# A transformer layer on eight cores: row blocks transposed by VectorE from a blocked layout in DRAM, x2 normalised during attention

## The chip, the cores and the metric

One Trainium2 chip, all eight cores, each with two of the 16 sequences (4,096 tokens). The cores exchange nothing. The time is the device time of the slowest core, in microseconds (us).

## The reference

```python
h = rmsnorm(x, g_attn)                        # per token, 1,024 features
x = x + gla(h, Wq, Wk, Wv, Wg, Wo)            # gated linear attention, 16 heads of 64
h = rmsnorm(x, g_ffn)                         # this x is "x2" below
x = x + (silu(h @ w1) * (h @ w2)) @ w3        # d_ff 2736
x = layernorm(x_in + x)                       # "y1" below
logits = groups of 16 tokens @ controller     # then max over the group
out  = expert layer routed by logits          # f1, bias, relu, f2, scatter
y = layernorm(y1 + out)
```

## The kernel before

Every engine runs a program written out by hand; semaphores are the only order between them. Tokens come in blocks of 128 (NS = 32 blocks, "row blocks") and tiles of 512 (NT = 8 tiles of four blocks). A tensor is stored either with tokens on the partitions ("rows") or with features on the partitions; the matmuls that contract over features want the second, so row blocks are transposed.

**Phase A, attention.** 37 slots. Slot s projects for block s, runs the recurrence for block s-4 and the output projection for block w = s-5. TensorE (PE) starts a slot with the gate projection `WG`, later transposes the next normalised x block (`xtr`, from XN, line 311). VectorE (DVE) writes XN (`xnorm`, line 829), and after `amask` and `state` copies the transposed block out of PSUM (`hevict`), then adds the attention output to x: `x2half(0)` and `x2half(1)` (line 945) make x2. The gate projection of the next slot waits for `x2half(1)`. GpSimd (POOL) makes xs = x2 + x; SyncE (SP) stores x2 and xs in DRAM (x2d, xsd). Slots 32 to 36 have no projections; in them TensorE already computes the first 11 column chunks of the feed-forward layer.

**Phase B, feed forward.** Tile t has 22 chunks mc of 128 columns: two groups of 8 matmuls (w1, line 570, and w2, line 576), `silu` on ScalarE (ACT), `umul` on DVE (line 1034); the second matmul group of a chunk waits for the `umul` two chunks back (one back in tile 0). Then the W3 stage: four row blocks, a = 0 to 3, of 44 matmuls each (line 648), after which DVE adds xs (ZB, line 1100) and normalises: Y1, stored in y1d. During chunks 12 to 21 the four x2 blocks of the next tile are loaded back (X2L), squared by ACT (`hsq`), scaled by DVE (`hnorm`), transposed by PE (`h2transpose`, line 542) and copied out times the gain by DVE (`h2evict`, line 1013). Y1 blocks are transposed by PE out of SBUF (`y1tr`, line 591): two in the W3 stage, two in chunks 2 and 5 of the next tile; `logits` (chunk 8) and `route` (chunk 9) need all four. The x2 blocks of tile 0 go the same way during slots 28 to 31 (`x2norm`, `x2evict`).

POOL also issues big casting transfers on its own DMA queue (q0; SP's is q1): w1 and w2 are staged as bf16 in DRAM in slots 6 to 17, and in tiles 0 to 3 it stages f1 and f2, 2 MB each per tile (`f1stage`, `f2stage`), behind four `hinv` (the inverse root of the mean square) that wait for the squares of chunks 12 to 18.

**Phase C** routes: selections by matmul, f1, f2 and the scatter, then the last layernorm.

Of the kernel before, what the change touches and what calls it, by code (L numbers as in the profile page):

```python
# [48 lines left out]
def build_nc():  # L49
# [29 lines left out]
    def sb_in(stack):  # L79
# [74 lines left out]
    SL = [sbt("SL%d" % i, [128, TW], BF16) for i in range(2)]  # L154
# [63 lines left out]
        "d_w12_0 d_w12_1 d_w12_2 d_w12_3 d_w12_4 d_w12_5 d_w3 d_wst d_x2e "  # L218
        "d_x2l0 d_x2l1 d_xsl0 d_xsl1 d_y10 d_y11 "
        "v_pad s_bss g_bra g_br v_hn v_h2 p_h2 p_w1 p_w2 p_w3 s_silu v_u v_z v_bst v_bag g_rsa g_rs g_wt v_y1 "  # L220
        "p_y1t v_y1t p_lg v_lg v_gm v_pm p_pt v_pt "
# [77 lines left out]
    def tensor_A(e):  # L299
# [4 lines left out]
        def xtr(n):  # L304
            e.wait_ge(S["v_xn"] if n < NS else S["v_hn"], n % NS + 1)
            if n > 0:
                e.wait_ge(S["v_ht"], min(n, NS))
            if n > NS:
                e.wait_ge(S["v_h2"], n - NS)
# [3 lines left out]
            i.then_inc(S["p_x"] if n < NS else S["p_h2"], 1)  # L313
# [4 lines left out]
        for s in range(NSLOT):  # L318
# [185 lines left out]
            if s < NS:  # L504
                if gl:
                    e.wait_ge(S["v_kT"], 2 * m + 2)
                xtr(s + 4)
# [25 lines left out]
    def h2transpose(e, n):  # L533
        bank = PKB[6]
        e.wait_ge(S["v_hn"], n + 1)
        y = 4 * (n // 4 - 1)
        if n > 0:
            e.wait_ge(S["v_h2"], n)
        if y > 0:
            e.wait_ge(S["v_y1t"], y)  # L540
        for kc in range(NKC):
            i = e.transpose(bank[:, kc * 128:(kc + 1) * 128], HN[n % 2][:, kc * 128:(kc + 1) * 128],
                            CN["ident"][:, :])
        i.then_inc(S["p_h2"], 1)

    def w12(e, t, mc):
# [4 lines left out]
        if t == 0:  # L551
            e.wait_ge(S["d_w12_%d" % (mc // 4)], 48 if mc // 4 == 5 else 16)
# [30 lines left out]
    def y1tr(e, n, h2done):  # L583
        e.wait_ge(S["v_y1"], n + 1)
        if n > 0:
            e.wait_ge(S["v_y1t"], n)
        e.wait_ge(S["v_h2"], min(NS, h2done))
        if n >= NS - 2:
            e.wait_ge(S["v_z"], 2 * NS)
        for kc in range(NKC):  # L590
            i = e.transpose((PKB[4] if n >= NS - 2 else PKB[6])[:, kc * 128:(kc + 1) * 128], Y1[n % 2][:, kc * 128:(kc + 1) * 128],
                            CN["ident"][:, :])
        i.then_inc(S["p_y1t"], 1)

    def logits(e, t):
# [3 lines left out]
        for kc in range(NKC):  # L599
            i = e.matmul(PK[mbank(t)][hs(kc % 2), :], CTL[:, kc, :], H2[t % 2][:, kc, :],  # L600
# [10 lines left out]
    def tensor_B(e):  # L611
        PZ, PTB, PM, PMB = PK[4:6], PKB[6], PK[7], PKB[7]

        for t in range(NT):
            for mc in range(FC):
# [13 lines left out]
                if t + 1 < NT and mc in (14, 16, 18, 20):  # L629
                    h2transpose(e, 4 * (t + 1) + (mc - 14) // 2)  # L630
# [6 lines left out]
            for a in range(4):  # L637
# [19 lines left out]
                if a >= 2:  # L657
                    y1tr(e, 4 * t + a - 2, 4 * t + 8)
        y1tr(e, NS - 2, NS)
# [20 lines left out]
    def tensor_C(e):  # L680
# [40 lines left out]
        for it in range(8):  # L721
            for q in range(4):
# [5 lines left out]
                if it == 0 and q == 0:  # L728
                    y1tr(e, NS - 1, NS)
                if it == 0 and q == 1:  # L730
                    logits(e, NT - 1)
                if it == 0 and q == 2:
# [70 lines left out]
    def vector_A(e):  # L803
# [47 lines left out]
        for s in range(NSLOT):  # L851
# [84 lines left out]
            def x2half(half):  # L936
                e.wait_ge(S["p_wo"], 2 * w + half + 1)
                if half == 0:
# [4 lines left out]
                    if 2 <= w < 6:  # L943
                        e.wait_ge(S["s_bss"], w - 1)
# [30 lines left out]
            if pj:  # L975
                scan(2 * s + 1)
                dqk(2 * s)
            if s + 4 < NS:
                xnorm(s + 4)
            elif s < NS:  # L980
                x2norm(s + 4 - NS)
# [8 lines left out]
            elif s < NS:  # L990
                if s == NS - 4:
                    e.wait_ge(S["d_c1"], 16 * 6)
                x2evict(s + 4 - NS)
# [10 lines left out]
    def hnorm(e, n):  # L1004
        e.wait_ge(S["g_br"], n + 1)
        if n >= 2:
            e.wait_ge(S["p_h2"], n - 1)
        e.tensor_scalar(HN[n % 2][:, :], X2L[n % 2][:, :], ST[:, 32 + n:33 + n], 32.0,
                        ALU.mult, ALU.mult).then_inc(S["v_hn"], 1)

    def h2evict(e, n):
        e.wait_ge(S["p_h2"], n + 1)
        e.tensor_tensor(H2[(n // 4) % 2][:, :, (n % 4) * 128:(n % 4 + 1) * 128],
                        PKB[6][:, :].rearrange("p (c n) -> p c n", n=128),
                        GF[:, :].rearrange("p c -> p c ()").broadcast_to([128, NKC, 128]),
# [46 lines left out]
    def vector_B(e):  # L1062
        PZ, PTB, PM, PMB = PK[4:6], PKB[6], PK[7], PKB[7]

        for t in range(NT):
            for mc in range(FC):
# [18 lines left out]
                if t + 1 < NT and mc in (15, 17, 19, 21):  # L1085
                    h2evict(e, 4 * (t + 1) + (mc - 15) // 2)
            if t == 0:
                join_A(e)
            for a in range(4):
# [16 lines left out]
                if a >= 2:  # L1106
                    yevict(e, n - 2)
# [815 lines left out]
```

## Time and profile before

| | |
|---|---|
| median of 3 runs | 2062.45 us (2062.19 to 2066.25) |
| the profiled execution, time | 2065.52 us |
| its span on the slowest core (core 5) | 2064.0 us |
| spans of the eight cores | 2053.6 to 2064.0 us |
| granted TensorE clock, mean of a core | 0.992 to 0.995 |

The profile names an instruction by its line in the kernel, its engine and "out<-in". A duration of a PE matmul contains its pipeline; the rate is read from the starts of neighbours. A bracket at a row's end is the time its engine stood idle before it and what ended that.

### The profile page before, as it was taken

How to read it: one execution, taken by the hardware profiler on the slowest of the kernel's cores; microseconds unless marked ns; L12 is line 12 of the kernel's file. 1: busy time of each engine (PE TensorE's matmuls, PEld its weight loads, DVE VectorE, ACT ScalarE, POOL GpSimd, SP SyncE). 2: the span in 40 equal slices, each digit the busy share in tenths (PEclk: the TensorE clock that was granted, in tenths of full speed). 3: DMA queues.
4: the chain of work that ended last, by engine and by line, in shares of the span. 5: the costliest groups of instructions: out<-in, count | busy, mean ns of one | idle time of the engine just before them, and what ended most of it. 6: DMA issues, size and time to landing. Idle time of an engine off the chain costs nothing.

```text
span 2064.0 us, 43732 instructions; the slowest of 8 cores (2053.6 to 2064.0 us)
## 1 busy us (share of the span) xinstructions
PE 1970.0 (95%) x14624; PEld 952.6 (46%) x14624; DVE 1156.1 (56%) x2045; ACT 837.2 (41%) x1519; POOL 560.8 (27%) x743
## 2 busy tenths in 40 slices
PE   5799999999999998999999999999999999899998
PEld 2244444444444444444444444444444444784333
DVE  4757777777787885343333334243333323676776
ACT  4656666666666551202112020201102010786776
POOL 3524444344433332100100000000000001455664
PEclk9999999999999999999999999999999999999999
DMA  9545766745521237390623517000010106436533
GB/s 259 156 65 70 94 93 91 92 68 88 88 60 37 63 110 197 125 144 26 78 62 49 96 19 112 25 23 31 23 41 13 41 2 209 151 116 183 164 136 123
DMA packets 97750, 187.03 MB, mean 91 GB/s; under 512 B 17776, under 2 KB 45552, under 8 KB 95696
## 3 DMA queue, kind: packets, MB, share of 16 engines
q0 software_dynamic: 37504, 74.46, 24.4%
q1 hardware_dynamic: 60032, 109.79, 16.6%
q8 instruction: 126, 2.06, 0.4%
q14 instruction: 88, 0.72, 0.1%
HBM read 192.25 MB, written 75.86 MB: 130 GB/s over the span
## 4 chain that ended last, share of the span: by engine, by line
PE 78%; DVE 8%; issue 5%; DMA 4%; ACT 3%; SPq 1%; DVEq 0%; POOL 0%; ACTq 0%; POOLq 0%
PE PK L570 14%; PE PK L576 14%; PE PK L648 11%; PE PK L334 10%; PE PK L771 5%; PE PK L343 5%; PE PK L353 4%; PE PK L715 3%; PE PK L753 3%; DMA XSL<-xsd 3%; DVE BF L874 2%; PE PK L699 2%; DVE AM L906 1%; PE PK L395 1%; DVE SS L921 1%
## 5 line engine op out<-in xcount | busy, mean ns | idle before, releaser
L1377 ACT ACTIVATE SL<-PK 128x512 bf16<-128x512 f32 (+1 forms) x176 | 105.1, 597 | 762.9 <-PE PK L570 737.0
L1034 DVE TENSOR_TENSOR UB<-SL,PK 128x512 bf16<-128x512 bf16 x168 | 115.3, 686 | 387.7 <-PE PK L576 386.1
L570 PE MATMUL PK<-H,W 128*128 128x512 bf16 x1344 | 317.7, 379 | 0.4 <-issue 0.4
L576 PE MATMUL PK<-H,W 128*128 128x512 bf16 x1344 | 317.5, 379 | 0.0
L648 PE MATMUL PK<-W,UB 128*128 128x512 bf16 x1344 | 298.2, 379 | 3.1 <-DVE ZB L1100 3.1
L576 PEld LDWEIGHTS PK<-H,W 128*128 128x128 bf16 x1344 | 131.5, 98 | 158.6
L648 PEld LDWEIGHTS PK<-W,UB 128*128 128x128 bf16 x1344 | 128.4, 98 | 159.8 <-issue 10.9
L570 PEld LDWEIGHTS PK<-H,W 128*128 128x128 bf16 x1344 | 127.9, 98 | 147.0 <-issue 3.4
L1536 POOL TENSOR_TENSOR QT<-QR,EQ 128x512 bf16<-128x512 bf16 x64 | 75.8, 1184 | 407.6 <-ACT EQ L1295 407.6
L334 PE MATMUL PK<-HT,WQ 128*128 128x512 bf16 x512 | 121.9, 381 | 8.2 <-ACT UF L1241 6.0
L353 PE MATMUL PK<-WO,OT 128*128 128x512 bf16 x512 | 122.8, 383 | 0.7 <-ACT QR L1259 0.6
L343 PE MATMUL PK<-WV,HT 128*128 128x512 bf16 x512 | 122.4, 384 | 0.9 <-issue 0.5
L334 PE MATMUL PK<-HT,WG 128*128 128x512 bf16 x512 | 120.3, 390 | 2.2 <-DVE HT L834 1.6
L334 PE MATMUL PK<-HT,WK 128*128 128x512 bf16 x512 | 121.9, 381 | 0.0
L1100 DVE TENSOR_TENSOR ZB<-PK,XSL 128x512 f32<-128x512 f32 x64 | 44.2, 690 | 133.3 <-PE PK L648 82.6
L1404 ACT CAST SE<-PK 128x512 bf16<-128x512 f32 x160 | 84.3, 593 | 65.8 <-PE PK L715 63.4
L1449 POOL TENSOR_SCALAR stats<-stats 128x1 f32<-128x1 f32 x32 | 7.8, 243 | 371.3 <-ACT HN L1366 371.2
L1562 POOL TENSOR_SCALAR RS<-BAG 128x1 f32<-128x1 f32 x32 | 7.1, 221 | 371.0 <-DVE BAG L1111 371.0
L867 DVE TENSOR_SCALAR UF<-UF 128x512 f32<-128x512 f32 x64 | 38.7, 605 | 92.7 <-ACT UF L1241 92.2
L921 DVE TENSOR_TENSOR SS<-TS,EE 128x256 bf16<-128x256 f32 x128 | 79.8, 624 | 14.0 <-DVE TS L918 0.9
L906 DVE TENSOR_TENSOR AM<-PK,kmaskc 128x512 bf16<-128x512 f32 x128 | 82.0, 681 | 5.3 <-PE PK L378 5.3
L874 DVE TENSOR_TENSOR_SCAN BF<-UF 128x512 f32<-128x512 f32 x64 | 82.2, 1284 | 1.7 <-ACT UF L1245 1.5
(173 smaller groups left out, 3142.3 us busy)
## 6 DMA issues: line engine op xcount, KB each, us to landing
y<-OU SPq DMA_DIRECT2D x32, 512.0 KB, 3.4
w12d<-w POOLq DMA_DIRECT2D x10, 1024.0 KB, 16.3
W<-w12d POOLq DMA_DIRECT2D x5, 2048.0 KB, 11.7
x2d<-permreg SPq DMA_DIRECT2D x32, 256.0 KB, 2.1
xsd<-permreg SPq DMA_DIRECT2D x32, 256.0 KB, 2.5
XSL<-xsd SPq DMA_DIRECT2D x32, 256.0 KB, 3.0
f1d<-f POOLq DMA_DIRECT2D x4, 2048.0 KB, 24.3
f2d<-f POOLq DMA_DIRECT2D x4, 2048.0 KB, 43.4
```

The lines of the kernel that those rows point to most:

```text
L334: i = e.matmul(bank[:, :], wt[:, kc, h * 128:(h + 1) * 128], ht[:, kc, :], start=(kc == 0), stop=(kc == NKC - 1))
L343: i = e.matmul(bank[:, :], ht[:, kc, j * 128:(j + 1) * 128], WV[:, kc, half * 512:(half + 1) * 512], start=(kc == 0), stop=(kc == NKC - 1))
L353: i = e.matmul(bank[:, :], OT[w % 2][:, kc, :], WO[:, kc, half * 512:(half + 1) * 512], start=(kc == 0), stop=(kc == NKC - 1))
L570: i = e.matmul(PK[b1][0:rows, :], W12[:, wslice(0, kc, mc)], H2[t % 2][:, kc, :], start=(kc == 0), stop=(kc == NKC - 1))
L576: i = e.matmul(PK[b2][0:rows, :], W12[:, wslice(1, kc, mc)], H2[t % 2][:, kc, :], start=(kc == 0), stop=(kc == NKC - 1))
L648: i = e.matmul(PZ[half][:, :], UB[:, kc, a * 128:(a + 1) * 128], W3[:, kc, half * 512:(half + 1) * 512], start=(kc == 0 and half == 0), st ...
L771: i = e.matmul(PK[6 + half][:, :], PX[p % 3][:, b, a * 128:(a + 1) * 128], IB[(p * 8 + b) % IBR][:, half * 512:(half + 1) * 512], start=(b ...
L874: e.tensor_tensor_scan(bf[:, :], UF[h % 2][:, :], UF[h % 2][:, :], 0.0, ALU.add, ALU.bypass).then_inc(S["v_scan"], 1)
L906: e.tensor_tensor(AM[g][hh][:, :, :], (PS0, PS1)[hh][:, :].rearrange("p (a n) -> p a n", n=128), CN["maskc"][:, :].rearrange("p n -> p () ...
L921: e.tensor_tensor(SS[g][(cc + 1) % 3][:, :, :], TS[g][:, :, :], EE[mt % 2][:, 2 * mj + c + 1, 4 * g:4 * g + 4].rearrange("p a -> p a ()") ...
L1034: e.tensor_tensor(UB[:, mc, :], SL[k % 2][:, :], PK[b2][:, :], ALU.mult).then_inc(S["v_u"], 1)
L1377: e.activation(SL[k % 2][0:rows, :], PK[w12bank(t, mc)[0]][0:rows, :], AF.Silu).then_inc(S["s_silu"], 1)
```

## The change

1. **Layout.** Features are put in another order over partitions and chunks: feature 256g + 32k + r stands on partition 32g + r of chunk k. w1, w2, their tail WT, the controller and the gain are loaded in that order, by four transfers of 32 partitions where there was one.
2. **Transposes.** All PE transposes of x2 and y1 blocks go (`x2early`, `h2transpose`, `y1tr`). A block is read from DRAM by four transfers (`hload`, `ypload`), each of 32 partitions by 4 runs of 256 elements (512 bytes); one DVE instruction then transposes all its 32x32 squares (`h2row`, `yrowtr`), and for x2 a second multiplies by the gain in place.
3. **Norm of x2 in attention.** ACT squares x2 (`x2sq`) one slot later, behind lnq(2s); POOL's `hinv` and DVE's `hnorm` (in place, before `xnorm`) follow, and what SP stores in x2d is already normalised. `hsq` and `hnorm` leave phase B.
4. **Order.** SP issues the first x2 loads a slot ahead; y1 rows are transposed in chunks 1, 3, 5 and 7 of the next tile. The last tile's go later into phase C, with its `route`. With no `hinv` in phase B, `f1stage` and `f2stage` of tile t stand right behind the last row block's layernorm step (`lninv`) of tile t-1.

```diff
@@ tensor_B
-                if t > 0 and mc == 2:
-                    y1tr(e, 4 * t - 2, 4 * t + 4)
-                if t > 0 and mc == 5:
-                    y1tr(e, 4 * t - 1, 4 * t + 4)
...
-                if t + 1 < NT and mc in (14, 16, 18, 20):
-                    h2transpose(e, 4 * (t + 1) + (mc - 14) // 2)
@@ vector_A
+            if w > 0:
+                hnorm(e, w - 1)
             if s + 4 < NS:
                 xnorm(s + 4)
-            elif s < NS:
-                x2norm(s + 4 - NS)
...
-                x2evict(s + 4 - NS)
+                    e.wait_ge(S["p_v"], 2 * (NS - 4))
+                h2row(e, s + 4 - NS)
@@ vector
+    def h2row(e, n):
+        e.wait_ge(S["d_x2l%d" % (n % 2)], 64 * (n // 2 + 1))
+        e.transpose(h2rows(n).rearrange("p k (q t) -> p q k t", t=32), hrow(n)[:, :]).then_inc(S["v_tr"], 1)
+        e.wait_ge(S["v_tr"], n + 1)
+        e.tensor_tensor(h2rows(n), h2rows(n), GF[:, :].rearrange("p c -> p c ()").broadcast_to([128, NKC, 128]),
                         ALU.mult).then_inc(S["v_h2"], 1)
+    def yrowtr(e, n):
+        e.wait_ge(S["d_xf%d" % (n % 2)], ypcount(n))
+        e.transpose(yrows(n).rearrange("p k (q t) -> p q k t", t=32), HN[n % 2][:, :]).then_inc(S["v_y1t"], 1)
@@ vector_B
+                if t > 0 and mc in (1, 3, 5, 7):
+                    yrowtr(e, 4 * t - 4 + mc // 2)
@@ scalar_A
             if pj:
                 lnq(2 * s)
+                if s > LAG_W:
+                    x2sq(e, s - LAG_W - 1)
@@ gpsimd_A
+                for g in range(4):
+                    e.dma_start(out=WT[g * 32:(g + 1) * 32, :, 0:DFT], in_=w1v[g, :, :, DFW:DFF]
+                                ).then_inc(S["d_w12_5"], 16)
+                    e.dma_start(out=WT[g * 32:(g + 1) * 32, :, 64:64 + DFT], in_=w2v[g, :, :, DFW:DFF]
+                                ).then_inc(S["d_w12_5"], 16)
...
+            if s > LAG_W:
+                hinv(e, s - LAG_W - 1)
@@ gpsimd_B
         for t in range(NT):
-            if t + 1 < NT:
-                for i in range(4):
-                    hinv(e, 4 * (t + 1) + i)
@@ sync_prog
+        def hload(n):
             e.wait_ge(S["d_s2%d" % (n % 2)], 16 * (n // 2 + 1))
+            if n < 4:
+                e.wait_ge(S["p_x"], min(NS, NS - 1 + n))
+            if n in (2, 3) or n >= 6:
+                e.wait_ge(S["v_tr"], n - 1)
+            for g in range(4):
+                e.dma_start(out=prow(hrow(n), g), in_=drow(x2d, n, g)).then_inc(S["d_x2l%d" % (n % 2)], 16)
+        def ypload(n):
+            e.wait_ge(S["d_y1%d" % (n % 2)], 16 * (n // 2 + 1))
+            if n >= 2:
+                e.wait_ge(S["v_y1t"], n - 1)
+            for g in range(4):
+                e.dma_start(out=prow(HN[n % 2], g), in_=drow(y1d, n, g)).then_inc(S["d_xf%d" % (n % 2)], 16)
...
             if t > 0:
+                ypload(4 * t - 2)
+                ypload(4 * t - 1)
```

How it moves instructions, at three places. First DVE in an ordinary slot of phase A, from the last `dqk(2s)` instruction on; before:

```order
575 L900 SCALAR_TENSOR_TENSOR LK<-LK,BF 128x512 [waits s_lk]
576 L829 TENSOR_SCALAR XN<-XP,stats 128x1024 [waits g_r,p_x]
577 L906 TENSOR_TENSOR AM<-PK,kmaskc 128x512 [waits p_sc]
578 L906 TENSOR_TENSOR AM<-PK,kmaskc 128x512
579 L918 TENSOR_TENSOR TS<-PK,SS 128x256 [waits p_U,v_S]
```

and of the change (line numbers are those of its own file):

```order
586 L874 SCALAR_TENSOR_TENSOR LK<-LK,BF 128x512 [waits s_lk]
587 L980 TENSOR_SCALAR permreg<-permreg,stats 128x1024 [waits g_br,g_xs]
588 L803 TENSOR_SCALAR XN<-XP,stats 128x1024 [waits g_r,p_x]
589 L880 TENSOR_TENSOR AM<-PK,kmaskc 128x512 [waits p_sc]
590 L880 TENSOR_TENSOR AM<-PK,kmaskc 128x512
```

`hnorm` (permreg holds x2) now stands ahead of `xnorm`. Second, POOL in slot 32; before, with the xs of block 27 right behind the two WT transfers:

```order
320 L1488 DMA W<-w12d 128x2048
321 L1503 MEMSET WT 128x8x16
322 L1504 DMA WT<-w 128x8x48
323 L1505 DMA WT<-w 128x8x48
324 L1554 TENSOR_TENSOR permreg<-permreg,permtm 128x1024 [waits v_x2,d_ss1]
```

and of the change, with eight transfers and then `hinv(26)` (stats), which DVE's `hnorm(26)` of this slot waits for:

```order
364 L1446 DMA W<-w12d 128x2048
365 L1461 MEMSET WT 128x8x16
366 L1463 DMA WT<-w 32x8x48
367 L1465 DMA WT<-w 32x8x48
368 L1463 DMA WT<-w 32x8x48
369 L1465 DMA WT<-w 32x8x48
370 L1463 DMA WT<-w 32x8x48
371 L1465 DMA WT<-w 32x8x48
372 L1463 DMA WT<-w 32x8x48
373 L1465 DMA WT<-w 32x8x48
374 L1408 TENSOR_SCALAR stats<-stats 128x1 [waits s_bss]
375 L1410 TENSOR_TENSOR stats<-stats,kcols 128x1 [waits g_bra]
```

The `hinv` is queued behind six more transfers than POOL had there. Third, SP from the last y1 store of tile 0 on, that is at the start of tile 1; before:

```order
112 L1800 DMA y1d<-Y 128x1024 [waits v_y1]
113 L1771 DMA XSL<-xsd 128x1024
114 L1754 DMA X2L<-x2d 128x1024 [waits v_hn] x4
115 L1775 DMA pmd<-permreg 8x8x256 [waits v_pm]
116 L1775 DMA pmd<-permreg 8x8x256
```

and of the change:

```order
125 L1774 DMA y1d<-Y 128x1024 [waits v_y1]
126 L1740 DMA XSL<-xsd 128x1024
127 L1716 DMA X2L<-x2d 32x4x256 [waits d_s20,v_tr]
128 L1716 DMA X2L<-x2d 32x4x256 x3
129 L1716 DMA X2L<-x2d 32x4x256 [waits d_s21,v_tr]
130 L1716 DMA X2L<-x2d 32x4x256 x3
131 L1737 DMA HN<-y1d 32x4x256 [waits d_y10,v_y1t]
132 L1737 DMA HN<-y1d 32x4x256 x3
133 L1737 DMA HN<-y1d 32x4x256 [waits d_y11,v_y1t]
134 L1737 DMA HN<-y1d 32x4x256 x3
```

The loads of y1 blocks 2 and 3 (HN<-y1d) stand behind eight transfers of x2 blocks 8 and 9.

## Rows read from the trace of the kernel before

**Rows 1.** The profile's page: span and TensorE's busy time

```profile
span 2064.0 us, 43732 instructions; the slowest of 8 cores (2053.6 to 2064.0 us)
PE 1970.0 (95%) x14624; PEld 952.6 (46%) x14624; DVE 1156.1 (56%) x2045; ACT 837.2 (41%) x1519; POOL 560.8 (27%) x743
```

**Rows 2.** Instructions grouped by line: count | busy us, mean ns | idle before

```profile
L648 PE MATMUL PK<-W,UB 128*128 128x512 bf16 x1344 | 298.2, 379 | 3.1 <-DVE ZB L1100 3.1
...
L591 PE MATMUL PK<-kident,Y 128*128 128x128 bf16 x256 | 19.5, 219 | 2.2 <-DVE H L1038 2.2
L542 PE MATMUL PK<-kident,HN 128*128 128x128 bf16 x224 | 17.1, 219 | 0.0
...
L1013 DVE TENSOR_TENSOR H<-PK,gfcol 128x1024 bf16<-128x1024 bf16 x28 | 34.1, 1219 | 0.2
...
L1366 ACT ACTIVATE HN<-X2L 128x1024 bf16<-128x1024 bf16 x28 | 29.3, 1047 | 2.3 <-DMA X2L<-x2d 2.3
```

**Rows 3.** Timeline (start us, duration): PE round one transposed block, tile 0, chunk 15

```profile
865.36 0.61 PE L542 MATMUL PK<-kident,HN 128*128 128x128 bf16 x8
...
865.81 1.89 PE L570 MATMUL PK<-H,W 128*128 128x512 bf16 x8
```

**Rows 4.** Timeline of slot 25, from inside it to the next gate projection

```profile
620.94 0.22 ACT L1252 ACTIVATE EE<-ED 128x9 f32<-128x9 f32 x1 [1.76 <-DVE ED L888]
...
623.63 0.48 DVE L829 TENSOR_SCALAR XN<-XP,stats 128x1024 bf16<-128x1024 bf16 x1
...
624.03 1.28 DVE L906 TENSOR_TENSOR AM<-PK,kmaskc 128x512 bf16<-128x512 f32 x2
...
624.37 0.61 PE L311 MATMUL PK<-kident,XN 128*128 128x128 bf16 x8
...
628.63 0.67 DVE L945 TENSOR_TENSOR permreg<-permtm,PK 128x512 bf16<-128x512 bf16 x1
...
629.52 0.81 PE L334 MATMUL PK<-HT,WG 128*128 128x512 bf16 x3
```

**Rows 5.** Timeline of slot 32: the last WT transfer, and DVE's `amask(1)`

```profile
778.62 0.92 POOL L1505 DMA_DIRECT2D WT<-w  x1
...
779.48 0.69 DVE L906 TENSOR_TENSOR AM<-PK,kmaskc 128x512 bf16<-128x512 f32 x1 [1.10 <-PE PK L378]
```

**Rows 6.** DMA queues from 1028 to 1034 us: packets, MB, share of 16 engines

```profile
q0 software_dynamic: 244, 0.50, 76.0%
q1 hardware_dynamic: 233, 0.44, 23.5%
```

**Rows 7.** DMA issues: an XSL at 1022 us; f2 staging, tile 1; x2 loads, tile 5

```profile
XSL<-xsd SPq DMA_DIRECT2D x1, 256.0 KB, 13.9
...
f2d<-f POOLq DMA_DIRECT2D x1, 2048.0 KB, 43.1
...
X2L<-x2d SPq DMA_DIRECT2D x4, 256.0 KB, 2.9
```

**Rows 8.** Timeline of tile 1: end of the last `lninv`, SP, `umul(5)`, chunk 9, f1 staging

```profile
932.07 0.57 POOL L1564 TENSOR_TENSOR RS<-RS,kcols 128x1 f32<-128x1 f32 x1
...
934.65 0.88 SPq L1754 DMA_DIRECT2D X2L<-x2d  x2
...
950.83 0.69 DVE L1034 TENSOR_TENSOR UB<-SL,PK 128x512 bf16<-128x512 bf16 x1 [2.77 <-PE PK L576]
...
962.38 1.90 PE L570 MATMUL PK<-H,W 128*128 128x512 bf16 x8
...
995.96 0.86 POOL L1570 DMA_DIRECT2D f1d<-f  x1
```

**Rows 9.** Busy us from 49 to 54 us, then granted clock (PEclk), DMA share, GB/s

```profile
49.00:54.00 5.00, 4.53 (x14) 1.73 (x15) 3.92 (x8) 3.25 (x6) 2.93 (x5) 0.66 0.98 292
```

**Rows 10.** Timeline of tile 0: `h2evict` of blocks 4 and 6

```profile
870.21 1.22 DVE L1013 TENSOR_TENSOR H<-PK,gfcol 128x1024 bf16<-128x1024 bf16 x1
...
884.91 1.22 DVE L1013 TENSOR_TENSOR H<-PK,gfcol 128x1024 bf16<-128x1024 bf16 x1
```

More of the change, by code:

```diff
@@ L153, in build_nc @@
     UB = sbt("UB", [128, FC, TW], BF16)
-    SL = [sbt("SL%d" % i, [128, TW], BF16) for i in range(2)]
+    SLR = sbt("SLR", [128, 2 * TW], BF16)
+    SL = [SLR[:, i * TW:(i + 1) * TW] for i in range(2)]
+    SLG = SLR.bitcast(F32)[0:NES, :].rearrange("p (g n) -> p g n", n=GRP)
     X2L = [sbt("X2L%d" % i, [128, D], BF16) for i in range(2)]
@@ L531, in tensor_A @@
                 vproj(P1, 1)
[L533 to L544, printed above, removed]
     def w12(e, t, mc):
@@ L581, in mbank @@
         return 5 if t == NT - 1 else 7
[L583 to L593, printed above, removed]
     def logits(e, t):
@@ L727, in tensor_C @@
                     f1pair(it - 1, 2 * q + 1)
[L728 to L730 removed]
+                if it == 1 and q == 0:
                     logits(e, NT - 1)
[L732 removed]
+                if it == 1 and q == 1:
                     permtr(e, NT - 1)
@@ L1105, in vector_B @@
                     e.bn_stats(BST[:, half, :], ZB[:, half * 512:(half + 1) * 512]).then_inc(S["v_bst"], 1)
-                if a >= 2:
-                    yevict(e, n - 2)
+                if t == NT - 1 and a >= 2:
+                    yrowtr(e, n - 2)
                 e.wait_ge(S["v_bst"], 2 * n + 2)
@@ L1325, in scalar_A @@
                 sqk(2 * s)
+            if s > LAG_W and not pj:
+                x2sq(e, s - LAG_W - 1)
             ka, kb, kc_ = early(s)
@@ L1336, in scalar_A @@
                 lnq(2 * s)
+                if s > LAG_W:
+                    x2sq(e, s - LAG_W - 1)
                 expE(2 * s + 1)
@@ L1383, in scalar_B @@
                     continue
-                if t + 1 < NT and mc in (12, 14, 16, 18):
-                    hsq(e, 4 * (t + 1) + (mc - 12) // 2)
                 silu(e, t, mc)
+                if t == 0 and mc == NEARLY:
+                    x2sq(e, NS - 1)
     def scalar_C(e):
@@ L1736, in sync_prog @@
             e.dma_start(out=CN[k][:, :], in_=dC[k]).then_inc(S["d_c1"], 16)
-        e.dma_start(out=GF[:, :], in_=dW["gf"].rearrange("(c p) -> p c", p=128),
-                    allow_slow_non_contiguous=True).then_inc(S["d_c1"], 16)
+        for g in range(4):
+            e.dma_start(out=GF[g * 32:(g + 1) * 32, :],
+                        in_=dW["gf"][g * 256:(g + 1) * 256].rearrange("(k r) -> r k", r=32),
+                        allow_slow_non_contiguous=True).then_inc(S["d_c1"], 16)
         e.dma_start(out=FBC[:, :], in_=dW["fb"].rearrange("e s f -> (e s) f")
@@ L1787, in sync_prog @@
             if t + 1 < NT:
-                for i in range(2 if t == 0 else 0, 4):
-                    x2load(4 * (t + 1) + i)
+                for i in ((2, 3) if t == 0 else (0, 1)):
+                    hload(4 * (t + 1) + i)
             if t > 0:
+                ypload(4 * t - 2)
+                ypload(4 * t - 1)
                 e.wait_ge(S["v_pm"], t)
                 pmstore(t - 1)
+                if t + 1 < NT:
+                    hload(4 * (t + 1) + 2)
+                    hload(4 * (t + 1) + 3)
             if t == NT - 1:
```

179 lines of the change are left out of this document (71 added, 108 removed).

## The prediction

> **What bounds the kernel now.** I read the page first: TensorE is busy 1970.0 of 2064.0 us [rows 1]. Then the instructions grouped by line: in phase B the W3 matmuls stood idle for 3.1 us in all, waiting for DVE's ZB [rows 2]. So in phase B whatever leaves TensorE is won whole, as long as nothing makes it wait. Phase A is different. In the timeline of a slot the reader is to see a loop: XN starts at 623.63 and lasts 0.48 us, and TensorE's transpose of it starts at 624.37, 0.26 us behind its end; x2half(1) ends at 629.30 and the next gate projection starts at 629.52 [rows 4]. DVE and TensorE are both at their limit there: a microsecond put on DVE ahead of XN comes out of the slot. Last I read the DMA views, because the change turns short waits on TensorE into waits for loads.
>
> **What is removed.** Per block of 8 transposes: the group starts at 865.36 and the next matmuls at 865.81, so it costs 0.45 us, not the 0.61 of its row [rows 3]. 256 + 224 transposes [rows 2] are 60 groups: 60 x 0.45 = **27 us** off the path. The four of slots 28 to 31 don't count: DVE sets the pace there. The squares, hinv and hnorm that leave phase B were hidden under matmuls and give nothing. The 3.1 us of ZB waits came from XSL loads under the f1/f2 staging (one took 13.9 us against 2.9 for a load in a quiet tile [rows 7]); staging moves to the start of the tile, so of these some **2.4 us** go too (tile 0 keeps its part, my estimate 0.7).
>
> **ACT in the slots.** x2sq stands behind lnq(2s), where ACT sits idle 1.76 us until the next expE [rows 4]. A square of 128x1024 takes 1.05 us [rows 2]. It fits: 0. Its data (xs) are ready long before. Were the cover gone, it would cost up to 1.05 us a slot, 26 slots.
>
> **hnorm ahead of xnorm.** XN is the same instruction on the same shape: it ends DVE's use after 624.03 - 623.63 = 0.40 us [rows 4]. Slots 6 to 27 get one: 22 x 0.40 = **+8.8 us**. In slots 28 to 31 it replaces x2norm. Bounds: 0 if TensorE has slack that I don't see, 22 x 0.6 = 13.
>
> **h2row in slots 28 to 31.** The old evict took 1.22 us [rows 2]. The multiplication from SBUF is the same count of elements, I take 1.2. The transpose is in no row; bounds are 0.48 (the quickest 128x1024 bf16 instruction, XN [rows 4]) and twice 1.22. A rearrangement of every element is nearest to the 1.22 of a pass at one element at a time, so I take 1.1. Each slot is then 1.1 us longer on DVE, ahead of x2half(1): 4 x 1.1 = **+4.4** (1.9 to 9.8). The Trainium skill ("VectorE: DVE Perf Modes", section "The three transpose paths") gives 311 ns for 128x128 on VectorE, in 32x32 blocks only; eight of those would be 2.5 us and this term an estimated 10.
>
> **Slot 32.** POOL's second WT transfer ends at 779.54, and took 0.92 us [rows 5]. Now there are eight smaller ones. From 0.5 to 0.92 each, I take 0.65: 5.2 us where 1.85 stood, so POOL is free at 782.9; hinv(26) ends 0.9 later, hnorm(26) at 784.3, and amask(1), which stood at 779.48 after 1.10 us of idling, is 4.8 us late. Behind it are state, ocopy(1) and TensorE's intra(1). **+5 us** (3 to 8).
>
> **Tile 0.** Block 6 can only be loaded once h2row of block 4 has emptied its buffer: chunk 15's evict stood at 870.21, so the load starts at about 872.5. It is due where the evict of block 6 stood, 884.91 [rows 10]. POOL's W3 load runs then, and by the next paragraph 32 pieces per engine take 8 to 11 us behind some 4 of start: about 888, and block 7, queued behind it, about 900 where 892 is due. DVE passes that on to the first ZB, and TensorE waits for the bank: **+7 us** (0 to 12).
>
> **Tiles 1 to 3: the large term.** Between 1028 and 1034 us, with the staging in flight, q0 moved 244 packets and q1 233: the engines served both queues in turn, one packet each, and were full (76.0 + 23.5%) [rows 6]. A q0 packet took 0.76 x 6 x 16 / 244 = 0.30 us, a q1 packet of 2 KB 0.10. An old block load is 128 packets, 8 per engine; a new one is 512 of 512 bytes, 32 per engine. Under the staging each of these waits for one of q0's, so a block costs 32 x 0.33 = 10.6 us, whatever its bytes.
> And the staging now lies on them. It used to be issued at 995.96, behind hinv; without hinv it follows the lninv that ends at 932.64 [rows 8], and takes until 43 us later [rows 7], stretched by q1's share to about 979. SP issues into it, in order: y1 store and XSL (16 packets per engine), x2 blocks 8 and 9 (64; the old ones stood at 934.65 [rows 8]), y1 block 2 (32), y1 block 3 (32). Block 2 is the 112th packet: 935.4 + 16 x 0.40 + 96 x 0.33 = 973.5, landed at 975. DVE wants it behind umul(5), at 951.5 [rows 8]. DVE is in order: umul(6) and (7) are queued behind, then TensorE's second half of chunk 8. Block 3 lands when the staging is over, near 981.5; yrowtr(3) ends at 982.7, and logits, which now would start about 2.0 us ahead of chunk 9's 962.38 [rows 8], waits for it: 22.3 us of TensorE per tile, and the same in tiles 2 and 3: **+67 us**. Of each idle spell the clock can take more: after a start-up wait of some microseconds the granted clock was 0.66 over 5 us, partly at the lower level (1.2 GHz) of the two [rows 9]; that lost 0.34 x 5 = 1.7 us, so **+5**. Bounds: 0, if q1 were served first, to 28 a tile. Tiles 4 to 7 have no staging; a block lands there in 3 to 5 us and 14 are allowed.
> The Trainium skill ("DMA: Bandwidth & Descriptors", section "Queues, rings and completion order") has an engine drain a whole packet of about 9 to 17 descriptors from one ring before it turns to the other. A block's four transfers would then wait for four such turns, an estimated 4 x 4 = 16 us or more a block; the landing is capped by the staging's end all the same, near 980, and the term stays.
> A rule against it: the same page's "Specifications" has line rate from 512 bytes up, and pieces of 512 bytes meet that. In this kernel that rule would mean: an hload takes hardly longer than an old one, 13.9 at worst [rows 7], y1 block 2 is issued at about 938.5 and lands near 952 to 960, and the stall is 0 to 9 us a tile. It is the second case below.
>
> **Phase C.** The two y1tr there wait 2.2 us for DVE [rows 2], but the first selections need DVE as well; route moves and is hidden as little as before. I give it **-1**.
>
> **Sum.** -27 - 2.4 - 1 + 8.8 + 4.4 + 5 + 7 + 67 + 5 = +66.8, from 2065.52 of the profiled execution (span 2064.0, 1.5 around it) to 2132.3; against the median of 2062.45, 3.1 lower, 2129.3. I say **2130**.
>
> **Rivals.**
> - *Loads caught by the staging only in part* (the line-rate rule, or q1 served better than in turn): stalls of 0 to 9 us a tile, here 5: +66.8 - 72 + 15 = +10, 2072. For it: nothing in the trace has 512-byte loads beside q0. Against: one packet each, whatever its size, is what [rows 6] show.
> - *No stall from loads, faster.* The place is DVE's yrowtr(2) at chunk 5. If block 2 lands within 13 us of its issue, TensorE never waits and tile 0 loses nothing; then -30.4 + 8.8 + 4.4 + 5 = -12, 2050. The deciding point is a landing of 13 us for the y1 load under staging, with two x2 blocks ahead of it. Against it: the old XSL, with one 8-packet store ahead, took 13.9 [rows 7].
> - *The change does what it says, and attention also hides hnorm*: -30.4 + 9 = -21, 2041. Against it: the 0.26 us between XN and its transpose [rows 4].
> - *All is worse*: transposes at 2.4 us and 28 us a tile: 2155.
>
> **Chances.** Heavy stalls (2098 to 2155) 0.71; in part (2067 to 2098) 0.10; within 0.2%, 4.1 us either way, which is about what a measurement tells from no change, 0.05; faster 0.14, of the last two good cases. The likeliest case alone has 2105 to 2150. The range is 2060 to 2150: it takes in the partial case and leaves out the faster ones and the worst end, together 2 in 10. Faster 0.14, same 0.05, slower 0.81.
>
> **What would show it.** Right: in tiles 1 to 3 a DVE transpose of HN waits 15 us or more on DMA HN<-y1d, and TensorE's logits of these tiles stand late by about 22 us, tiles 4 to 7 not; the f1d transfer is issued within 2 us of the fourth lninv; a tile without staging is 3.6 us shorter; slots 6 to 27 are 0.4 us longer; amask(1) of slot 32 waits on POOL. Wrong: HN loads that land in under 13 us beside the staging, or slots of unchanged length.

## The result, and the profile after

The changed kernel takes **2147.05 us** (median of 4, 2146.43 to 2147.63) against 2062.59: ratio 1.040, interval [1.0388, 1.0413]. The forecast was 2130, in a range of 2060 to 2150: 17 us too low, and only 3 us inside the range's upper end. Some executions show one die at a lower clock and take up to 15% longer; ratios and verdicts here leave them out. Core 5 is the slowest in both profiles, so I compare its trace before and after; for the experiments too I read core 5, unless I say otherwise.

The page of the changed kernel; its second row answers to [rows 1], where TensorE (PE) was busy 95%:

```profile
span 2146.1 us, 42868 instructions; the slowest of 8 cores (2128.0 to 2146.1 us)
PE 1960.9 (91%) x14112; PEld 926.9 (43%) x14112; DVE 1233.2 (57%) x2077; ACT 840.5 (39%) x1519; POOL 590.3 (28%) x788
```

TensorE has 512 matmuls less and is busy 9.1 us less (in which the ones at a low clock count long), yet the span grew by 82.1. Where that happened, the starts of stages on core 5 tell (from the timelines, in us):

| stage | before | after | growth |
|---|---|---|---|
| slots 6 to 27 | 512.7 | 529.1 | +16.3 |
| slots 28 to 30 | 70.9 | 75.2 | +4.4 |
| slot 31 to tile 0's W3 matmuls | 143.4 | 148.5 | +5.1 |
| W3 of tile 0 to W3 of tile 1 | 118.1 | 153.8 | +35.7 |
| to W3 of tile 2 | 117.7 | 134.0 | +16.4 |
| to W3 of tile 3 | 118.4 | 135.3 | +16.9 |
| to W3 of tile 7, four tiles | 468.2 | 454.6 | -13.7 |
| from there to the end | 352.0 | 354.1 | +2.1 |

(The first six slots lost 1.1.) The last four tiles show what a tile is when no load is late: 113.64 us each, against 117.2 before (115.4 in the last interval, in which no x2 blocks of a next tile are transposed). The 3.6 us are eight transpose groups of 0.45 [rows 3], as worked out. Against 113.64, the three intervals ahead of them hold 40.2, 20.4 and 21.7 us of loss, together 82.3.

The waits of the whole execution (engine, what it was to write, line, releaser: us in total, times, longest):

```profile
DVE H L1010 <- DMA HN<-y1d: 81.2, 4, 27.4
PE PK L585 <- DVE UB L1006: 59.6, 3, 21.6
DVE H L985 <- DMA X2L<-x2d: 20.2, 2, 12.5
DVE permreg L980 <- POOL stats L1410: 4.9, 1, 4.9
```

Three y1 loads, one a tile, hold DVE for 24.7 to 27.4 us, and TensorE waits behind it for `umul` 59.6 us. How the longest comes about is in the timeline of tile 1 (start us, duration):

```profile
971.94 0.87 POOL L1538 DMA_DIRECT2D f1d<-f  x1
973.10 0.84 POOL L1542 DMA_DIRECT2D f2d<-f  x1 [0.29 <-issue]
...
975.99 6.84 SPq L1716 DMA_DIRECT2D X2L<-x2d  x8
...
988.28 19.35 SPq L1737 DMA_DIRECT2D HN<-y1d  x6
...
1017.70 1.25 DVE L1010 STREAM_TRANSPOSE H<-HN 128x1024 bf16<-128x1024 bf16 x1 [27.39 <-DMA HN<-y1d]
...
1019.66 3.57 PE L585 MATMUL PK<-H,W 128*128 128x512 bf16 x8 [21.58 <-DVE UB L1006]
1020.03 1.23 DVE L1010 STREAM_TRANSPOSE H<-HN 128x1024 bf16<-128x1024 bf16 x1
```

The staging is issued right behind the last `lninv`; the eight x2 transfers stand ahead of the y1 ones on SP, as in the order shown above. The two blocks are transposed within 2.4 us of each other, when the staging has run out. What the queues moved meanwhile, 990 to 1000 us (packets, MB, share of 16 engines):

```profile
q0 software_dynamic: 531, 1.05, 85.3%
q1 hardware_dynamic: 531, 0.24, 14.5%
```

One packet each, in turn, now of 2 KB on q0 and mostly 512 bytes on q1: [rows 6] carried over, and with packets of mostly a quarter the size q1 got less than a quarter of the data. What the idle spells do to the clock (busy us and count of PE, PEld, DVE, ACT, POOL; then granted clock, DMA share, GB/s):

```profile
926.00:946.00 20.00, 15.38 (x52) 5.68 (x53) 8.06 (x11) 0.00 (x0) 0.79 (x2) 0.77 0.97 124
1000.00:1018.00 18.00, 0.00 (x0) 0.00 (x0) 0.30 (x1) 0.00 (x0) 0.00 (x0) 0.51 0.94 140
1019.60:1023.20 3.60, 3.54 (x10) 1.08 (x12) 1.66 (x2) 0.60 (x1) 0.00 (x0) 0.50 0.00 0
```

While TensorE stood idle, and for its first eight matmuls afterwards (3.57 us, where eight take 1.8), the granted clock was at the lower level of 1.2 GHz. That is 1.8 us in tile 1. Tiles 2 and 3 lost 18.9 and 19.1 us to the wait; what is left of their loss, 1.5 and 2.6 us, I put down to the clock.

### The profile page after: what moved, and what is told of

Its sections match the earlier page's. It is cut to its first block, busy times and chain, and to the rows that moved or that the text cites. A ratio compares the mean times of both kernels' runs of the same rounds, so it can differ in the third digit from the quotient of the medians.

```text
span 2146.1 us, 42868 instructions; the slowest of 8 cores (2128.0 to 2146.1 us)
## 1 busy us (share of the span) xinstructions
PE 1960.9 (91%) x14112; PEld 926.9 (43%) x14112; DVE 1233.2 (57%) x2077; ACT 840.5 (39%) x1519; POOL 590.3 (28%) x788
## 4 chain that ended last, share of the span: by engine, by line
PE 65%; DVE 13%; issue 8%; ACT 4%; SPq 4%; DMA 4%; DVEq 1%; POOL 1%; ACTq 0%; POOLq 0%
PE PK L639 13%; PE PK L585 12%; PE PK L579 11%; PE PK L358 6%; PE PK L757 5%; PE PK L367 4%; DVE BF L848 3%; PE PK L739 3%; PE PK L703 3%; SPq L1737 3%; PE PK L377 3%; DMA HN<-y1d 2%; DVE AM L880 2%; PE PK L687 2%; DVE SS L895 1%
## 5 line engine op out<-in xcount | busy, mean ns | idle before, releaser
L1339 ACT ACTIVATE SLR<-PK 128x512 bf16<-128x512 f32 (+1 forms) x176 | 105.0, 597 | 837.0 <-PE PK L579 738.1
L585 PE MATMUL PK<-H,W 128*128 128x512 bf16 x1344 | 322.8, 384 | 59.6 <-DVE UB L1006 59.6
L579 PE MATMUL PK<-H,W 128*128 128x512 bf16 x1344 | 319.4, 381 | 0.2 <-issue 0.2
L1006 DVE TENSOR_TENSOR UB<-SLR,PK 128x512 bf16<-128x512 bf16 x168 | 114.9, 685 | 321.5 <-PE PK L585 313.9
L639 PEld LDWEIGHTS PK<-W,UB 128*128 128x128 bf16 x1344 | 129.8, 99 | 172.4 <-issue 24.2
L895 DVE TENSOR_TENSOR SS<-TS,EE 128x256 bf16<-128x256 f32 x128 | 93.2, 728 | 13.7 <-DVE TS L892 0.5
L1010 DVE STREAM_TRANSPOSE H<-HN 128x1024 bf16<-128x1024 bf16 x32 | 39.6, 1237 | 81.2 <-DMA HN<-y1d 81.2
L703 PE MATMUL PK<-PB,YR 128*128 128x128 bf16 x1024 | 71.0, 225 | 15.7 <-DVE SE L1110 9.9
```

The lines of the kernel that those rows point to most:

```text
L579: i = e.matmul(PK[b1][0:rows, :], W12[:, wslice(0, kc, mc)], H2[t % 2][:, kc, :], start=(kc == 0), stop=(kc == NKC - 1))
L585: i = e.matmul(PK[b2][0:rows, :], W12[:, wslice(1, kc, mc)], H2[t % 2][:, kc, :], start=(kc == 0), stop=(kc == NKC - 1))
L639: i = e.matmul(PZ[half][:, :], UB[:, kc, a * 128:(a + 1) * 128], W3[:, kc, half * 512:(half + 1) * 512], start=(kc == 0 and half == 0), st ...
L703: i = e.matmul(PK[(0, 2, 6)[n % 3] + kc // 4][:, (kc % 4) * 128:(kc % 4 + 1) * 128], YR[:, tt, kc * 128:(kc + 1) * 128], PB[n % 4][:, :, : ...
L895: e.tensor_tensor(SS[g][(cc + 1) % 3][:, :, :], TS[g][:, :, :], EE[mt % 2][:, 2 * mj + c + 1, 4 * g:4 * g + 4].rearrange("p a -> p a ()") ...
L1006: e.tensor_tensor(UB[:, mc, :], SL[k % 2][:, :], PK[b2][:, :], ALU.mult).then_inc(S["v_u"], 1)
```

## The experiments

### What makes the tiles long: four kernels on one chip

**staging_late** holds the staging back, on the changed kernel:

```diff
             if t < 4:
+                e.wait_ge(S["s_silu"], t * FC + 19)
                 f1stage(t)
                 f2stage(t)
```

> The change, with the f1 and f2 staging of tiles 0 to 3 held back until chunk 18's silu of its tile (before, it stood behind the squares of about that chunk). Theory A, the stalls come from y1 and x2 block loads whose many 512-byte packets take turns with staging packets: the waits on HN<-y1d and X2L<-x2d go, tiles 0 to 3 become as short as tiles 4 to 7 (3.6 us under those of before), so 2147 - 35.7 - 16.4 - 16.9 - 3 x 3.6 + 2 for XSL waits = about 2069 us. Theory B, the staging costs the same wherever it lies (it then catches the x2 loads of chunks 15 and 17 and XSL): stalls of about 10 us a tile, 2100 us or more.

Measured: ratio to before 1.0083 [1.0062, 1.0104]. The long waits on HN<-y1d are gone on every core (at most 4.1 us are left, in one wait), and from tile 1 on each tile takes 113.64 us on both cores shown here: the 65 us of tiles 1 to 3 were the staging's place. Tile 0 was a miss: theory A had put its loss at nothing. The spans of two cores:

```profile
core 4: 2085.2 us, clock 0.985
core 5: 2065.7 us, clock 0.992
```

and core 4's wait, which core 5 doesn't have:

```profile
DVE H L985 <- DMA X2L<-x2d: 20.9, 2, 12.4
```

In tile 0, x2 blocks 6 and 7 are loaded under the W3 load and then under a staging that chunk 18 still lets in; whether they slip through differs by core, and the slowest core sets the time.

**before_staging_early** does that one part alone, on the kernel before: `f1stage` and `f2stage` moved from behind the four `hinv` of the tile to ahead of them.

> The kernel before, with only the f1 and f2 staging moved to the start of its tile. Theory A: there are no y1 loads, and the x2 loads of the tile start (16 packets per engine) are due 40 us later, so nothing waits: 2060 us, 2.4 us of XSL waits less, the same as before within 0.2%. Theory B, that the staging at this place disturbs the tile by itself (its matmuls or its clock): 10 us a tile or more, 2090 us and up.

Measured: ratio 1.0011 [0.9988, 1.0033]: no difference. On core 5 the first six intervals from W3 to W3 are 117.21 us each, where before the first four were 118.1, 117.7, 118.4 and 118.4: DVE's waits on XSL fell from 25.1 to 6.0 us, and 3.7 us of TensorE's time went with them. So the staging at the start of a tile harms nothing by itself. It harms loads of many packets that are due at that time, and only the change has those.

**loads_plain** reads the same bytes in 2 KB packets:

```diff
-                e.dma_start(out=prow(HN[n % 2], g), in_=drow(y1d, n, g)).then_inc(...)
+                e.dma_start(out=HN[n % 2][g * 32:(g + 1) * 32, :],
+                            in_=y1d[n * 128 + g * 32:n * 128 + (g + 1) * 32, :]).then_inc(...)
```

and the same for x2 blocks from 4 on. The rearrangement of the features is left out, so the layer's output is another.

> The change, with the block loads of the feed-forward phase reading the same bytes as plain rows, 2 KB a packet, still in four transfers of 32 partitions: the rearrangement of the features is left out, so the layer computes on other numbers. An engine has 8 packets per block instead of 32. Theory A, packets count: y1 block 2 is packet 40 instead of 112, 40 x 0.40 = 16 us behind 976, so 992, and the stall of a tile with staging falls from 21.6 to 3 us, tile 0's from 11 to 2: 2147 - 3 x 20 - 9 = about 2080 us. Theory B, bytes count (the load waits for its share of the bandwidth): the same bytes, the same stalls, 2147 us. Against B, the change's trace shows as many q0 as q1 packets between 990 and 1010 us.

Measured: ratio 1.0156 [1.0139, 1.0174], where the change has 1.040. Same bytes, a quarter of the data packets, and some 50 us are back. That decides for packets and against bytes. In tile 1:

```profile
985.50 1.25 DVE L1010 STREAM_TRANSPOSE H<-HN 128x1024 bf16<-128x1024 bf16 x1 [10.12 <-DMA HN<-y1d]
991.49 1.25 DVE L1010 STREAM_TRANSPOSE H<-HN 128x1024 bf16<-128x1024 bf16 x1 [3.57 <-DMA HN<-y1d]
```

The staging of this tile was issued at 958.18, so y1 block 2 landed 27 us behind it, not the 16 expected, and the first three intervals still lose 11.7, 9.1 and 5.4 us against 113.64. In it too the queues took turns, from 976 to 986 us:

```profile
DMA packets 905, 1.51 MB, mean 151 GB/s; under 512 B 168, under 2 KB 168, under 8 KB 905
q0 software_dynamic: 453, 0.90, 75.2%
q1 hardware_dynamic: 452, 0.62, 27.2%
```

My count had left two things out. Of the 452 packets of q1, 152 hold 4 bytes: a transfer puts one on each engine besides its data, so a block of four transfers takes 12 turns here and 36 in the change, not 8 and 32. And q1 starts late under the staging. In the change SP issued the y1 store at 973.40, but from 974 to 980 us the queues moved

```profile
q0 software_dynamic: 260, 0.53, 79.1%
q1 hardware_dynamic: 1, 0.00, 0.1%
```

and only then began to alternate.

**y1_loads_first** swaps the order on SP:

```diff
+            if t > 0:
+                ypload(4 * t - 2)
+                ypload(4 * t - 1)
             if t + 1 < NT:
                 for i in ((2, 3) if t == 0 else (0, 1)):
                     hload(4 * (t + 1) + i)
             if t > 0:
-                ypload(4 * t - 2)
-                ypload(4 * t - 1)
                 e.wait_ge(S["v_pm"], t)
```

> The change, with SyncE issuing the two y1 block loads of a tile's start ahead of the two x2 block loads. Theory A, a queue is served in order and packets count: block 2 is packet 48 instead of 112, lands 17 us behind 976 (993) and is due at 990; block 3 is issued when its buffer is free (chunk 3, 985), lands 17 us later and is due at about 1000: some 7 us of stall a tile instead of 21.6 and 3 us of slow clock: 2147 - 3 x 17 = 2096 us. Theory C, the load is late because of the staging as such and not of what stands ahead of it in the queue: no change, 2147 us.

Measured: ratio 1.0319 [1.0294, 1.0344]. The two y1 loads of tile 1, on core 5:

```profile
996.14 1.25 DVE L1010 STREAM_TRANSPOSE H<-HN 128x1024 bf16<-128x1024 bf16 x1 [9.00 <-DMA HN<-y1d]
1007.15 1.25 DVE L1010 STREAM_TRANSPOSE H<-HN 128x1024 bf16<-128x1024 bf16 x1 [8.59 <-DMA HN<-y1d]
```

27.4 us of DVE wait became two of 9: place in the queue counts, and theory C is out. But I expected 7 us of TensorE's time a tile and the intervals of tiles 2 and 3 lose 12.4 and 9.9. Block 2 was in place at 996, not 993, behind the late start of q1 and the extra packets. Block 3 followed 11 us later. SP had issued it from 981.5 on, well before block 2 was in place, so no wait for its buffer held it, only its own turns behind those of block 2.

### What makes the slots long: three kernels on one chip

The undisturbed slot grew from 22.94 to 23.75 us, twice the 0.40 of the forecast. Slot 23 of the changed kernel:

```profile
586.15 0.48 DVE L980 TENSOR_SCALAR permreg<-permreg,stats 128x1024 bf16<-128x1024 bf16 x1
586.54 0.48 DVE L803 TENSOR_SCALAR XN<-XP,stats 128x1024 bf16<-128x1024 bf16 x1
...
588.48 1.14 POOL L1504 TENSOR_TENSOR KT<-KR,EK 128x512 bf16<-128x512 bf16 x1
588.65 1.25 DVE L895 TENSOR_TENSOR SS<-TS,EE 128x256 bf16<-128x256 f32 x1
```

The same two instructions before, in slot 25:

```profile
625.75 0.53 DVE L921 TENSOR_TENSOR SS<-TS,EE 128x256 bf16<-128x256 f32 x1
625.97 1.33 POOL L1539 TENSOR_TENSOR KT<-KR,EK 128x512 bf16<-128x512 bf16 x1
```

`hnorm` costs its 0.39. Then the first SS of `state(1, 0)`, which took 0.53 us when it started 0.22 us ahead of POOL's KT, starts 0.17 us behind KT and takes 1.25: it ends 0.28 us behind KT's end (589.62). How much of its work ran beside KT the rows don't tell. The Trainium skill ("GPSIMD Engine Reference", section "8. Key points") says that GpSimd shares its SBUF interfaces with VectorE and contends with DVE instructions that have two SBUF inputs; this multiplication has two (TS and EE), and the trace agrees. Two placings of `hnorm` test it.

**hnorm_behind_state:**

```diff
             if pj:
                 scan(2 * s + 1)
                 dqk(2 * s)
-            if w > 0:
-                hnorm(e, w - 1)
...
                 state(1, 0)
                 state(1, 1)
+            if w > 0:
+                hnorm(e, w - 1)
```

> The change, with hnorm behind both state steps of the slot's second half instead of ahead of xnorm. In the change an undisturbed slot is 23.75 us against 22.94 before: 0.80 us for an instruction that holds DVE for 0.40. Theory A, the other 0.40 is a collision: hnorm pushes DVE's SS multiplication into POOL's KT multiplication, where it took 1.25 us instead of 0.53. Here SS comes ahead of it again: slots of 23.35 us, 22 x 0.40 = 9 us less, 2138 us. Theory B, an instruction put there simply costs 0.8 us: slots stay at 23.75, 2147 us.

**hnorm_in_gap:** `hnorm` between the two instructions of `dqk(2s)`:

```diff
                                        ALU.max, ALU.add).then_inc(S["v_dq"], 1)
+                if mid:
+                    hnorm(e, w - 1)
                 e.wait_ge(S["s_lk"], h + 1)
```

> The change, with hnorm between the two halves of dqk(2s), where DVE waits 1.00 us for ACT's LK in every slot. Its input, hinv, ends 0.17 us before that gap. Theory A (DVE's order alone sets the cost): the gap hides it whole, slots of 22.95 us, 22 x 0.80 + 4 x 0.40 = 19 us less, 2128 us. Theory B (the gap is not free, since hinv comes too late for it or POOL's work slows down): slots of 23.2 us or more, 2134 us or more.

Measured: ratios 1.0326 [1.0275, 1.0377] and 1.0322 [1.0266, 1.0378]; these intervals are wide, so I read the slots. On core 5, slots 6 to 27 take 529.1 us in the change, 518.5 with `hnorm` behind the state steps and 510.7 in the gap; an undisturbed slot 23.75, 23.27 and 22.95. First the kernel with it behind the state steps, then the one with it in the gap:

```profile
580.37 0.54 DVE L895 TENSOR_TENSOR SS<-TS,EE 128x256 bf16<-128x256 f32 x1
...
580.60 1.32 POOL L1504 TENSOR_TENSOR KT<-KR,EK 128x512 bf16<-128x512 bf16 x1
...
582.12 0.48 DVE L980 TENSOR_SCALAR permreg<-permreg,stats 128x1024 bf16<-128x1024 bf16 x1
```

```profile
570.34 0.49 DVE L982 TENSOR_SCALAR permreg<-permreg,stats 128x1024 bf16<-128x1024 bf16 x1
...
571.33 0.69 DVE L876 SCALAR_TENSOR_TENSOR LK<-LK,BF 128x512 f32<-128x512 f32 x1 [0.50 <-ACT LK L1254]
```

The same `hnorm`, 0.48 us long, costs 0.81, 0.33 or 0.01 us of slot by its place. Where SS starts ahead of KT it takes 0.54 again, though the two overlap; in the gap it uses up half of a wait of 1.00 that DVE had anyway. Up to tile 0's W3 matmuls the gap gives back 18.6 us on core 5, as expected (19). The whole times don't show these gains as clearly, since the load stalls of a core differ from run to run: the three intervals with stalls add up to 423.2 us on core 5 in the change, 420.2 with `hnorm` behind the state steps and 426.3 in the gap.

**wt_behind_hinv** moves the loop of the eight WT transfers of slot 32 behind `hinv(e, s - LAG_W - 1)`.

> The change, with POOL's eight WT loads of slot 32 issued behind hinv(26) instead of ahead of it. Theory A: hnorm(26), which waited 4.93 us there, finds its input, and the slot is 4.9 us shorter: 2142 us. Theory B: TensorE has enough of tile 0's chunks to compute meanwhile, and only the wait's name changes: 2147 us.

Measured: ratio 1.0382 [1.0332, 1.0432], which can't tell 5 us. The trace can: in the change, and then here,

```profile
804.88 0.49 DVE L980 TENSOR_SCALAR permreg<-permreg,stats 128x1024 bf16<-128x1024 bf16 x1 [4.93 <-POOL stats L1410]
```

```profile
799.52 0.49 DVE L980 TENSOR_SCALAR permreg<-permreg,stats 128x1024 bf16<-128x1024 bf16 x1 [0.97 <-POOL stats L1410]
```

and from slot 31 to tile 0's W3 matmuls it is 143.6 us instead of 148.5: the 4.9 us are won whole on core 5 (2.2 to 6.6 on the eight cores).

### What the change is worth without its losses

**loads_only** mends the transfers alone. Each staging is put where nothing is due, and blocks 6 and 7 go early into buffers that are idle:

```diff
-            if t < 4:
-                f1stage(t)
-                f2stage(t)
+            if 1 <= t <= 4:
+                e.wait_ge(S["s_silu"], t * FC + 9)
+                f2stage(t - 1)
+            if t < 4:
+                e.wait_ge(S["s_silu"], t * FC + 22)
+                f1stage(t)
...
-        return (HN if n < 4 else X2L)[n % 2]
+        return (HN if n < 4 or n in (6, 7) else X2L)[n % 2]
...
+            if w == NS - LAG_W + 2:
+                hload(6)
+                hload(7)
```

> The change, with only its transfers rearranged: the eight stagings are spread out, f1 behind chunk 21 of tiles 0 to 3, f2 behind chunk 8 of tiles 1 to 4, and x2 blocks 6 and 7 are loaded two slots before tile 0's own part, into the HN buffers, which are idle then. Theory A, all that the change lost in the feed-forward phase were loads under a staging or under the W3 load: no wait on X2L<-x2d or HN<-y1d over 1 us is left, every tile takes 113.64 us on every core, 914.3 + 7 x 113.64 + 354.0 = 2063.8 us span, 2065 us. Theory B, one of them only moves (blocks 6 and 7 into the W1 and W2 loads, XSL under f1): 2075 us or more.

Measured: ratio 1.0021 [0.9979, 1.0064], span 2067.8 where 2063.8 was expected. On core 5 every interval from W3 to W3 is 113.63 or 113.64 us, tile 0's too; on core 0 they are 113.4 to 113.9. One wait of 4 to 5.6 us on HN<-y1d is left on each core, in the last tile, where none over 1 us was expected. So all the loss in the tiles was loads; the transposes' gain of 27 us is then spent in phase A.

**best** puts the three repairs together: `loads_only`, `hnorm_in_gap`, `wt_behind_hinv`.

> The change with all three repairs: transfers as in loads_only, hnorm in the gap of dqk(2s) as in hnorm_in_gap, the WT loads behind hinv(26) as in wt_behind_hinv. Theory A, the three losses are separate and add: loads_only's span of 2066 less 18.6 for hnorm and 4.9 for WT gives 2042 us, 1% under the kernel before. Theory B, phase A regains only part once the slots are short (the W1 and W2 loads or POOL become the bound): 2050 us or more.

Measured: ratio **0.992 [0.9896, 0.9944]**, slowest span 2047.8, core 5 2039.6. They add: tile 0's W3 starts at 890.4 us on core 5, where it stood at 889.6 before. The expected 2042 was 6 us low: the cores differ by 11 us, and I had reckoned with one.

**best_h2row_early** moves `h2row` of slots 28 to 31 to the start of the next slot, ahead of `umin`.

> As best, with the four h2row of slots 28 to 31 (a transpose of 1.24 us and a gain multiplication of 1.22) moved to the start of the next slot, ahead of umin, where DVE waits 1.0 to 1.3 us for ACT's UF. Theory A (only DVE's busy time counts there): each hides that much of its 2.46 us, 4 us less than best, 2038 us. Theory B (ACT's softplus behind umin is on the path, and umin is now late): no gain, 2042 us, or some loss.

Measured: ratio 0.9909 [0.9873, 0.9945]. The whole time can't tell it from `best`. Slots 28 to 30 fall from 25.2, 24.9, 25.1 us to 23.7, 24.2, 24.4 on core 5, 2.8 us in all (2.8 on every core). The W3 of tile 0 starts 4.0 us earlier there, but the rest of that stands in earlier slots, which the edit doesn't touch. That is theory A in kind, with 2.8 of its 4 us shown.

**y1_rows_behind_write** also moves `yrowtr(e, n - 2)` of the last tile from ahead of `bn_aggr` to behind the Y1 write.

> As best_h2row_early, with the last tile's two transposes of y1 rows in the W3 stage behind the Y1 write of their step, not ahead of bn_aggr. Theory A: in the change the first of them waited 4.2 us for its load, and with it bn_aggr, Y1 and the next ZB; here its wait lies beside TensorE's W3 matmuls, and the routing phase starts 2 to 4 us earlier: 2 to 4 us less than best_h2row_early, 2042 us. Theory B: TensorE's next bank is waited for either way, within 1 us of best_h2row_early.

Measured: ratio **0.9877 [0.9827, 0.9927]**, 2042.5 us, slowest span 2040.7: the fastest kernel of this study, though its interval takes in that of the one before it. The edit itself did little. The wait of 3.9 us ahead of `bn_aggr` is gone, yet the second group of selections comes 44.4 us behind the start of the last W3 stage, against 45.1 here and 44.1 in `best`: theory B. The kernel's lead over the one before it is within the noise.

## Why the prediction was nearly right, point by point

- **TensorE's 60 groups, -27.** Right where it can be read: 3.57 us in each tile with eight groups (117.21 to 113.64) and 1.78 in the one with four, 52 groups in all. The other eight stand in stages that hold other changes too.
- **ZB waits, -2.4.** Right in kind; `before_staging_early` gives 3.7.
- **Squares on ACT, 0.** Right: with `hnorm` in the gap, and x2sq in place, a slot is 22.95.
- **hnorm, +8.8.** Here the size failed: +16.3. The step was "the same instruction on the same shape, so 0.40 a slot, 22 x 0.40". It priced the instruction and not what it pushes: SS moved under POOL's KT, another 0.4 us a slot, and 22 x 0.8 would be 17.6 (the eight cores grew by 16.3 to 20.2 there, and the gap gave core 5 back 18.4). The bound of 13 fell with it.
- **h2row, +4.4.** The transpose took 1.24 us and held DVE for 1.34 (712.58 to 713.92 in the timeline), where I took 1.1. Slots 28 to 30 alone grew by 4.4; four times 1.34 is 5.4. The Trainium skill's 311 ns per 128x128 ("VectorE: DVE Perf Modes", section "The three transpose paths"), by which a block was an estimated 2.5 us, is twice what the trace shows for one instruction on 128x1024.
- **Slot 32, +5.** Right: 4.9, shown by `wt_behind_hinv`.
- **Tile 0, +7 (0 to 12).** Too small: about 16.8 (40.2 of the first interval less the 21.6 and 1.8 of tile 1). TensorE waited 11.8 us (7.2, 3.8 and 0.8); a clock of 0.77 over 20 us makes an estimated 0.23 x 20 = 4.6 of the rest. I had let the blocks compete with the W3 load alone, and forgot the staging that is issued behind it, ahead of these loads; the clock I counted for tiles 1 to 3 only.
- **Tiles 1 to 3, +67 and +5 for the clock.** Right in mechanism, and near in size: 59.6 of wait and 5.9 of clock, 65.5. The turn-taking, the order on SP and the place at `umul(6)` are all in the trace. I had block 2 landing 42 us behind the issue of the staging and block 3 49; their transposes started 45.8 and 48.1 us behind it, though I had missed the late start of q1 and the 4-byte packets.
- **Phase C, -1.** It was +2.1. The last tile's first `yrowtr` waited 4.2 us ahead of `bn_aggr`, which I had not looked at. All eight cores grew there, by 1.6 to 4.1 us. But `loads_only`, `best` and `best_h2row_early`, whose code from there on is the change's, took 353.0, 353.8 and 350.7 us on core 5, and `before_staging_early`, with the old code there, 349.1 to 354.1 on the eight cores. So neither its size nor its cause is settled; moving the `yrowtr` (`y1_rows_behind_write`) shortened nothing.

By the terms: 66.8 were forecast, 82.1 came on core 5; the surplus is hnorm (+7.5), tile 0 (+9.8), phase C (+3.1) and slots 28 to 31 (+1), less 6.5 in tiles 1 to 3; the rest comes to +0.4 in sum. So the number came near for the most part because the largest term, the stalls of tiles 1 to 3, was right; the 6.5 us that it was too high hid part of the other misses, and that was luck.

The rival of line rate (loads caught only in part, 2072) falls by `loads_plain`: with 512-byte pieces a packet costs its turn, not its bytes. The Trainium skill's rule that an engine drains a packet of about 9 to 17 descriptors before it turns ("DMA: Bandwidth & Descriptors", section "Queues, rings and completion order") is not what the records look like here, if one record is one descriptor: in stretches of 2 us, in which an engine serves some 6 or 7 of either queue, they stay level, 108 beside 109 from 994 to 996 us and 104 beside 103 from 1002 to 1004.

## What to carry to other kernels

When a load is cut into smaller pieces, count its packets per engine and look at which other queue is busy when it is due: under the bulk transfer on another queue each packet waited here for one of the other's, whether it held 4 bytes, 512 or 2 KB. An instruction put ahead of others costs its own time plus what it pushes into the neighbours; look for a place where its engine waits anyway, and check what POOL does at the new time of each DVE instruction with two SBUF inputs. A change that looks 4% slower may hold a gain of 1%: here the same work with its stagings, eight transfers and one instruction elsewhere, and two idle buffers used, went from 1.040 to 0.992.

## What the runs showed of the hardware that I had not expected

- DVE's transpose of all 32x32 squares of a 128x1024 bf16 block takes 1.24 us, near the gain multiplication on the same elements (1.22).
- A DVE multiplication of two SBUF operands that started 0.17 us behind a POOL one ended 0.28 us behind it and took 1.25 us; started 0.22 us ahead of it, it took 0.53.
- SP itself was held when it issued into the staging: six issues stretched over 19.35 us (988.28), where four take 1.74 without one. A full queue would explain it; no run here shows the cause.
- The two queues took turns at one packet each for packets of 512 bytes and of 2 KB alike (531 to 531, 453 to 452).
- Behind a staging issued just before, q1 moved one packet in 6 us, against 260 of q0, with its first transfer issued 0.6 us ahead of that stretch.
